# The last stage of a two-layer tower: loops of two batches, a split maximum in bf16, and a new order of the work

### What is the reference?

```python
def _L1_attn_ref(x, Wq, Wk, Wv, Wo, w_score):
    q, k, v = proj(Wq), proj(Wk), proj(Wv)
    idx_scores = jnp.einsum('bhtd,d->bht', k, w_score)
    _, top_idx = jax.lax.top_k(idx_scores, top_k)
    k_sparse = jnp.take_along_axis(k, idx, axis=2)
    v_sparse = jnp.take_along_axis(v, idx, axis=2)
    scores = jnp.einsum('bhtd,bhkd->bhtk', q, k_sparse) * scale
    attn = jax.nn.softmax(scores, axis=-1)
    out = jnp.einsum('bhtk,bhkd->bhtd', attn, v_sparse)
    ...
    return jnp.einsum('btd,ed->bte', out, Wo)

def _L1_ffn_ref(x, W_r, W_k, W_v, mu_r, mu_k):
    x_prev = jnp.concatenate([jnp.zeros((B, 1, C), x.dtype), x[:, :-1, :]], axis=1)
    xr = mu_r * x + (1.0 - mu_r) * x_prev
    xk = mu_k * x + (1.0 - mu_k) * x_prev
    r = jax.nn.sigmoid(jnp.einsum('btc,dc->btd', xr, W_r))
    k_act = jnp.square(jax.nn.relu(jnp.einsum('btc,dc->btd', xk, W_k)))
    return r * jnp.einsum('btc,dc->btd', k_act, W_v)
...
    h = h + _L1_attn_ref(_layernorm(h, axis=-1), ...)
    h = h + _L1_ffn_ref(_layernorm(h, axis=-1), ...)
```

### What was edited?

TensorE, ScalarE and the DMA queue go over two batches in each turn of their loops (VectorE and GpSimd stay at four). The maxima are split into three bf16 parts by four small VectorE operations behind the reduction, so that the turn of the maxima and the product that takes them off are in bf16; `minus` sums the three parts. The turn of the maxima moves from the end of one TensorE body to the start of the next, ahead of the gathered keys, and its copy on ScalarE likewise. The gathered keys come ahead of the scores less maxima, the keys' copies by parity ahead of the exponentials, and the turn of x moves into the middle of the body, its copy and the two shifted products one batch earlier on ScalarE. VectorE does both mixes right behind the residual, and the choice of keys behind the moments.

```diff
-        minus = tmp("minus", [P, KT, 2, TOPK, 2])
+        pick3 = tmp("pick3", [P, 2])
+        minus = tmp("minus", [P, KT, 2, TOPK, 2], BF16)
...
-        mx = tmp("mx", [P, 4, 32])
-        mxT = tmp("mxT", [P, P])
+        mx = tmp("mx", [P, 2, 4, 8])
+        mxp = tmp("mxp", [P, 4, 4, 8], BF16)
+        mxT = tmp("mxT", [P, P], BF16)
...
+        psX = psD[:].bitcast(BF16)
...
-                over_four(sp, body)
+                over_batches(sp, body, 4, 2)
...
                 def largest_turned(at):
                     wait(pe, S["mx_ready"], at.count(1, 1))
                     wait(pe, S["aT_ready"], at.count(1))
-                    turn(psD[:, 0:P], mx[:].rearrange("p s x -> p (s x)"), G.ident[:]).then_inc(S["mx_turned"], 1)
+                    turn(psX[:, 0:P], mxp[:].rearrange("p s c x -> p (s c x)"), G.identb[:]).then_inc(S["mx_turned"], 1)
...
                 def x4_turned(at):
                     wait(pe, S["x4_ready"], at.count(1, 1))
-                    wait(pe, S["rv_ready"], at.count(1))
+                    wait(pe, S["kr_ready"], at.count(1))
...
                 def receptance(at):
                     wait(pe, S["xm_ready"], at.count(2, 1))
+                    wait(pe, S["rv_ready"], at.count(1))
...
                 def mixed(at):
                     wait(pe, S["ka_ready"], at.count(1, 1))
+                    wait(pe, S["xp_ready"], at.count(1, 2), NB)
...
                 def body(at):
                     near = around(at)
                     if 0 in near:
-                        scores_less_largest(at)
+                        largest_turned(at)
                     if 1 in near:
                         gather_keys(near[1])
+                    if 0 in near:
+                        scores_less_largest(at)
                     if -2 in near:
                         receptance(near[-2])
...
                     if -2 in near:
                         keys(near[-2])
                     if 1 in near:
+                        scores(near[1])
+                    if -1 in near:
+                        x4_turned(near[-1])
+                    if 1 in near:
                         gather_values(near[1])
-                        scores(near[1])
                     if -2 in near:
                         mixed(near[-2])
                     if 0 in near:
                         attention_out(at)
-                    if 1 in near:
-                        largest_turned(near[1])
-                    if -1 in near:
-                        x4_turned(near[-1])
...
-                over_four(pe, body)
+                over_batches(pe, body, 4, 2)
...
                 def body(at):
                     near = around(at)
-                    if -2 in near:
-                        x4_copied(near[-2])
-                        shifted(near[-2], 0)
-                        shifted(near[-2], 1)
+                    if 0 in near:
+                        largest_copied(at)
+                    if 1 in near:
+                        kept_keys(near[1])
                     if 0 in near:
                         exps(at)
-                    if 1 in near:
-                        kept_keys(near[1])
                     if -2 in near:
                         squashed(near[-2])
                         rectified(near[-2])
                         squares(near[-2])
+                    if -1 in near:
+                        x4_copied(near[-1])
+                        shifted(near[-1], 0)
+                        shifted(near[-1], 1)
                     if 1 in near:
                         kept_values(near[1])
-                        largest_copied(near[1])
...
-                over_four(act, body)
+                over_batches(act, body, 4, 2)
...
                 def largest(at):
                     wait(dve, S["s_summed"], at.count(1, 1))
+                    steps.after(v.tensor_reduce(mx[:, 0].rearrange("p s (x h) -> p s x h", h=2),
+                                                psS[:].rearrange("p s (x j h) -> p s x h j", j=TOPK, h=2), AX.X, ALU.max))
+
+                def largest_parts(at):
                     wait(dve, S["mx_turned"], at.count(1))
-                    v.tensor_reduce(mx[:, :, 0:8].rearrange("p s (x h) -> p s x h", h=2),
-                                    psS[:].rearrange("p s (x j h) -> p s x h j", j=TOPK, h=2), AX.X, ALU.max).then_inc(S["mx_ready"], 1)
+                    steps.after(v.tensor_copy(mxp[:, :, 0], mx[:, 0]))
+                    steps.after(v.tensor_tensor(mx[:, 1], mx[:, 0], mxp[:, :, 0], ALU.subtract))
+                    steps.after(v.tensor_copy(mxp[:, :, 1], mx[:, 1]))
+                    v.tensor_tensor(mxp[:, :, 2], mx[:, 1], mxp[:, :, 1], ALU.subtract).then_inc(S["mx_ready"], 1)
...
                 def body(at):
                     near = around(at)
                     if -1 in near:
                         residual(near[-1])
+                    if -2 in near:
+                        mixes(near[-2], 0)
+                        mixes(near[-2], 1)
+                    if -1 in near:
+                        moments3(near[-1])
                     if 2 in near:
                         select(near[2])
-                    if -2 in near:
-                        mixes(near[-2], 0)
-                    if -1 in near:
-                        moments3(near[-1])
-                    if -2 in near:
-                        mixes(near[-2], 1)
                     if -1 in near:
                         norm3(near[-1])
                     if 0 in near:
                         normalised(at)
                     if 1 in near:
                         largest(near[1])
+                        largest_parts(near[1])
                     if -2 in near:
                         finished(near[-2])
...
-                        steps.after(v.tensor_scalar(minus[:, kt, hg], pick[:, r0:r0 + 2].unsqueeze(1).broadcast_to([P, TOPK, 2]),
+                        steps.after(v.tensor_tensor(pick3[:], pick[:, r0:r0 + 2], pick[:, 8 + r0:8 + r0 + 2], ALU.add))
+                        steps.after(v.tensor_tensor(pick3[:], pick3[:], pick[:, 16 + r0:16 + r0 + 2], ALU.add))
+                        steps.after(v.tensor_scalar(minus[:, kt, hg], pick3[:].unsqueeze(1).broadcast_to([P, TOPK, 2]),
                                                     -1.0, None, ALU.mult))
```

More of the change, by code:

```diff
@@ L1859, in _ @@
                 scores(At(0))
-                largest_turned(At(0))
-                over_four(pe, body)
+                over_batches(pe, body, 4, 2)
                 body(At(NB))
@@ L1887, in largest_copied @@
                     wait(act, S["less_summed"], at.count(1))
-                    a.copy(mxT[:], psD[:, 0:P]).then_inc(S["mxT_ready"], 1)
+                    a.copy(mxT[:], psX[:, 0:P]).then_inc(S["mxT_ready"], 1)
                 def exps(at):
@@ L1945, in _ @@
                 kept_values(At(0))
-                largest_copied(At(0))
-                over_four(act, body)
+                over_batches(act, body, 4, 2)
                 body(At(NB))
@@ L2066, in _ @@
                         r0 = 4 * kt + 2 * hg
-                        steps.after(v.tensor_scalar(minus[:, kt, hg], pick[:, r0:r0 + 2].unsqueeze(1).broadcast_to([P, TOPK, 2]),
+                        steps.after(v.tensor_tensor(pick3[:], pick[:, r0:r0 + 2], pick[:, 8 + r0:8 + r0 + 2], ALU.add))
+                        steps.after(v.tensor_tensor(pick3[:], pick3[:], pick[:, 16 + r0:16 + r0 + 2], ALU.add))
+                        steps.after(v.tensor_scalar(minus[:, kt, hg], pick3[:].unsqueeze(1).broadcast_to([P, TOPK, 2]),
                                                     -1.0, None, ALU.mult))
                 steps.after(v.tensor_copy(head_sum[:], parity[:, 1, :].unsqueeze(2).broadcast_to([P, 2, HD])))
-                steps.after(v.memset(mx[:], 0.0))
+                steps.after(v.memset(mxp[:], 0.0))
                 v.memset(xp[:, :, 0:1], 0.0).then_inc(S["init"], 1)
@@ L2074, in _ @@
                 largest(At(0))
+                largest_parts(At(0))
                 over_four(dve, body, [steps])
```

### Where does the old version spend its time?

One profiled execution on the slowest core, in us unless ns is written; L12 is line 12 of the kernel. 1 busy time (PEld: TensorE's weight loads), 2 busy tenths in 40 slices (PEclk: granted clock), 3 DMA queues, 4 the chain that ended last, 5 costly groups with the idle time before them and its releaser, 6 DMA issues. The chain is left out here.

```text
span 3624.8 us, 104271 instructions
## 1 busy us (share of the span) xinstructions
PE 3151.9 (87%) x38291; PEld 2517.5 (69%) x38291; DVE 2823.3 (78%) x5429; ACT 2132.1 (59%) x3298; POOL 514.3 (14%) x346
## 2 busy tenths in 40 slices
PE   1799999999899788788879999994599999999998
PEld 1455655665788677577668888884477777777776
DVE  8577777777666899888868888887777777777775
ACT  1688888888455677688844444452244444444444
POOL 1000000000000577500001111110011111111111
PEclk6799999999999999999989999997699999999999
DMA  1211111111577788788867767762223323333331
GB/s 57 64 47 46 51 47 46 50 48 47 214 257 256 271 320 321 271 324 321 322 224 245 243 241 246 245 238 108 76 99 107 107 89 107 94 102 107 95 101 57
DMA packets 191592, 571.60 MB, mean 158 GB/s; under 512 B 21793, under 2 KB 60066, under 8 KB 191394
## 3 DMA queue, kind: packets, MB, share of 16 engines
q1 hardware_dynamic: 191394, 568.55, 44.8%
HBM read 278.01 MB, written 290.46 MB: 157 GB/s over the span
## 5 line engine op out<-in xcount | busy, mean ns | idle before, releaser
L741 ACT ACTIVATE a_e<-a0ps_scores 128x768 f32<-128x768 f32 x512 | 386.8, 807 | 63.6 <-PE a0ps_scores L628 59.3
L896 PE MATMUL pps_ps<-p_xhl,w_upT_hi 128*128 128x256 f16 x1536 | 257.9, 274 | 64.0 <-DVE p_xhl L911 63.8
L2002 DVE RECIPROCAL b_rec<-bps_sums 128x512 f32<-128x512 f32 x64 | 214.9, 3358 | 126.4 <-issue 117.8
L896 PE MATMUL sps_ps<-s_xhl,w_upT_hi 128*128 128x256 f16 x1536 | 257.9, 274 | 58.6 <-DVE s_xhl L911 58.6
L1348 PE MATMUL dps_down<-w_downT_hi,d_ohl 128*128 128x256 f16 x1536 | 275.8, 275 | 15.1 <-DVE d_ohl L1492 15.1
L896 PE MATMUL gps<-g_xhl,w_gateT_hi 128*128 128x256 f16 x1536 | 254.7, 274 | 13.4 <-DVE g_xhl L911 13.4
L1136 POOL TENSOR_TENSOR s_gs<-s_gi,s_sq 128x1536 int32<-128x1536 int32 x64 | 221.3, 3457 | 103.8 <-DVE s_sq L1115 103.8
L643 PE MATMUL a0ps_values<-a_e,a_xv 128*32 128x256 f32 (+1 forms) x4096 | 220.4, 333 | 0.2 <-ACT a_e L741 0.2
L896 PEld LDWEIGHTS pps_ps<-p_xhl,w_upT_hi 128*128 128x128 f16 x1536 | 146.1, 98 | 98.2 <-ACT p_ui L1209 49.1
L1348 PE MATMUL dps_down<-w_downT_lo,d_ohl 128*128 128x256 f16 x768 | 211.1, 275 | 0.0
L896 PEld LDWEIGHTS sps_ps<-s_xhl,w_upT_hi 128*128 128x128 f16 x1536 | 148.2, 98 | 90.4 <-issue 59.7
(11 more groups left out here) (270 smaller groups left out, 8560.7 us busy)
## 6 DMA issues: line engine op xcount, KB each, us to landing
gate_dram<-g_gate SPq DMA_DIRECT2D x64, 768.0 KB, 3.6
s_gate<-gate_dram SPq DMA_DIRECT2D x64, 768.0 KB, 4.9
gated_dram<-s_gs SPq DMA_DIRECT2D x64, 768.0 KB, 3.6
p_gs<-gated_dram SPq DMA_DIRECT2D x64, 768.0 KB, 5.0
prod_dram<-p_prod SPq DMA_DIRECT2D x64, 768.0 KB, 3.7
d_prod<-prod_dram SPq DMA_DIRECT2D x64, 768.0 KB, 5.8
kv_dram<-d_kv SPq DMA_DIRECT2D x64, 768.0 KB, 3.6
b_kv<-kv_dram SPq DMA_DIRECT2D x64, 768.0 KB, 5.5
```

Source lines behind the costliest of these rows:

```text
L741: a.activation(e[:, n % 4], psS[:, 2 * pr:2 * pr + 2, 0:384], ACT.Exp, scale=ATT_SCALE).then_inc(S["exp_ready"], 1)
L896: ins = mm(out[:, t], w[:, dh, t * P:(t + 1) * P], x[:, dh, :], start=n == 0, stop=n == 3 * DH - 1)
L2002: steps.after(v.reciprocal(rec[:], psD[:]))
```

### How long did it take before?

| what | value |
|---|---|
| median of 3 runs | 3623.25 us (3622.71 to 3626.46) |
| the profiled execution's own time | 3626.54 us |
| its span | 3624.8 us |
| busy over the span: TensorE, VectorE, ScalarE, GpSimd | 87%, 78%, 59%, 14% |
| granted TensorE clock, mean | 0.958 |
| copy of the turned maxima (L1888), first to last of 64 | 2581.2 to 3579.1 us |
| TensorE busy in each 120 us from 2640 to 3600 us, mean | 114.50 us |
| VectorE and ScalarE busy in the same, mean | 92.88 and 54.70 us |
| matmul records of one batch, last stage (15,680 in 64 batches) | 245 |
| matmul records of one batch, first attention stage (two batches to a turn) | 354 |

### What did the forecast say?

TensorE was taken to bound the last stage; from 3623 us, 45 us for reloads at loop turns and 22 us for shorter batches came off, giving 3556 us, range 3528 to 3588.

### What happened to the run time?

The kernel now needs 2.6% less time.

The changed kernel took 3528.89 us (3528.0 to 3530.27) against 3624.76 us (medians of four runs each): 0.9736 of the time before, 95% interval 0.9719 to 0.9753, or 96 us less. The profiled execution has a span of 3526.6 us and a mean granted clock of 0.962. The copies of the turned maxima (turned is transposed), one for each of 64 batches, run from 2582.6 to 3485.2 us, 902.6 us; before they took 997.9 us. The first copy starts within 1.4 us of where it did before, so the gain lies in the last stage, and 95.3 us of it between these two copies.

The account below looks back on a forecast made before the run.

Parts of the forecast that it names:

- both terms of the sum, 45 and 22 us: Last stage: 45 us saved at loop turns, and 22 us from batches shortened by 0.35 us, 64 times.
- the ring over VectorE: Last stage: VectorE steps and TensorE work wait on each other in a cycle, about 14.5 us, holding batches at 14.6 us.
- the reload of TensorE's loop: Last stage: the four-batch loop loads instructions again at its turns; a loop of two would not, saving 45 us.
- the stands ahead of one line, 34.5 us: TensorE's idle put down to "issue" ahead of L1770, the scores, taken as 34.5 us for 14 turns.
- The strongest way to slower: Loop of two also reloaded, 15 more turns at some 3 us, batches staying 14.95 us: 3668 us; any slowdown 0.06.
- 0.35: Microseconds saved per batch inside a loop turn of the last stage, from 14.95 to 14.6 us, 22 us over 64 batches.
- 0.5 us off TensorE's work: Bf16 for the maxima's correction halves two short groups, L1776 and the turn of the maxima: 0.5 us less a batch.
- the forecast's second term: Inside the last stage's batches, bf16 maxima bring 14.6 us a batch, 0.35 x 64 = 22 us less.

### Why was the prediction right?

The forecast was 3556 us, between 3528 and 3588; 3528.89 us lies at the lower edge. Direction and mechanisms held; both terms of the sum, 45 and 22 us, were too small, and one step, the ring over VectorE, was wrong.

**The main cause is the reload of TensorE's loop, 59 of the 96 us.** The forecast gave 45 us to it. With TensorE's loop alone set from four batches to two, the kernel before fell from 3627.95 to 3568.94 us, 59 us, and with TensorE's loop alone set back to four, the kernel after rose from 3528.89 to 3605.28 us. In both the instruction packets in the stage went and came with it: 93 in 600 us before, none with two batches, 96 with four again. Only the size of this term failed: it was built on the stands ahead of one line, 34.5 us, which it took for 14 turns where the trace has 13 stands, and 10 us for the rest. In the trace the rest is 22 us: the 13 long batches took 57 us beyond 14.95 us each, 4.4 us a turn, since five of the stands are followed by a second one, 4.6 us together, and nine by work at a lower granted clock (a mean of 0.71 over 5.8 us in one turn). The strongest way to slower, that a loop of two would be reloaded as well and 3668 us result, did not come.

The Trainium skill, "Runtime: NRT & Kernel Launch", section "Instruction fetch mechanics", says that TensorE's instruction memory is 128 KiB, refilled in blocks of 16 KiB, and that a taken branch to a target outside the current window of two blocks must fetch that block before it goes on. The trace agrees on the block: 93 packets carried 1.52 MB, 16.3 KB each. At about 64 us a turn that is some 10 packets, or 160 KB, for a loop of four, and by estimate half of it for a loop of two, so the two lie on either side of the stated 128 KiB. On the window of two blocks the runs differ: the loop of two, five blocks by this estimate, turned for 600 us without one packet.

**Inside the batch the bf16 product gives 0.61 us, not 0.35.** The forecast took 0.5 us off TensorE's work and then let a ring over VectorE hold the batch at 14.6 us. TensorE's work fell from 14.95 to 14.34 us a batch, all of it in the scores less maxima: from the start of that group to the next group 1.97 us before (3068.25 to 3070.22) and 1.35 after (3084.36 to 3085.71). First the two starts before, then the timeline after:

```profile
3068.25 0.71 PE L1770 MATMUL bps_scores<-b_qT,b_kbd 32*128 32x256 f32 x8
...
3070.22 0.85 PE L1725 MATMUL bps_keys<-b_sel,b_kv 128*32 128x128 bf16 x48
```

```profile
3083.57 0.85 PE L1728 MATMUL bps_keys<-b_sel,b_kv 128*32 128x128 bf16 x48
3084.36 0.71 PE L1773 MATMUL bps_scores<-b_qT,b_kbd 32*128 32x256 f32 x8
3084.89 0.29 PE L1779 MATMUL bps_scores<-b_mxT,b_minus 32*128 32x128 bf16 x8
3085.01 0.67 PE L1773 MATMUL bps_scores<-b_qT,b_kbd 32*128 32x256 f32 x8
3085.49 0.29 PE L1779 MATMUL bps_scores<-b_mxT,b_minus 32*128 32x128 bf16 x8
3085.71 1.99 PE L1818 MATMUL bps_ffn<-w_rT,b_xm 128*128 128x256 f32 x8
```

With four-byte maxima put back in the kernel after, the batch took 15.00 us and the kernel 3570.22 us, so in the new order this part is worth 41 us.

**The ring was mis-sized: that is the step that was wrong.** The forecast had a chain that closes on itself every batch: VectorE's reciprocal, product, reduction and small steps, and TensorE's way from the turn of the maxima back to the values, 14.5 us with hand-overs, as long as TensorE's own work. The small steps were put at 1.3 us; from the end of the reduction to their own they took 0.88:

```profile
3075.35 3.36 DVE L2014 RECIPROCAL b_rec<-bps_sums 128x512 f32<-128x512 f32 x1 [0.56 <-DVE b_x L494]
...
3078.19 0.66 PE L1810 MATMUL bps_ffn<-ident,b_x 128*128 128x128 f32 x4
...
3079.35 2.28 DVE L2000 TENSOR_REDUCE b_mx<-bps_scores 128x32 f32<-128x2048 f32 x1
...
3082.32 0.19 DVE L2009 TENSOR_TENSOR b_mxp<-b_mx,b_mxp 128x32 bf16<-128x32 f32 x1
3082.43 0.68 DVE L2049 SCALAR_TENSOR_TENSOR b_rv<-b_th,bps_ffn 128x512 f32<-128x512 f32 x1
...
3083.43 0.22 PE L1765 MATMUL bps_sums<-identb,b_mxp 128*128 128x128 bf16 x1
...
3089.69 3.36 DVE L2014 RECIPROCAL b_rec<-bps_sums 128x512 f32<-128x512 f32 x1 [0.40 <-DVE b_x L494]
```

The reciprocal starts at 3075.35 and the maxima are ready at 3082.51, 7.16 us; from the turn at 3083.43 to the next reciprocal at 3089.69 are 6.26. That is 13.4 us, and 0.9 us pass between the two, hand-over included, so the ring has slack and TensorE's 14.34 us set the pace. Leaving three of the four small steps out of the kernel after changed nothing: 3529.39 us.

**What the forecast did not see is why the order was changed.** Its sum has no term for the new order. With four-byte maxima none is needed: 3570.22 us in the new order, 3568.94 in the old one with TensorE's loop of two. With bf16 maxima it decides: the same loops and the same maxima in the old order took 3591.48 us, 63 us more than the kernel after and 22 us more than the old order with four-byte maxima and TensorE's loop of two. So it is partly luck that the forecast's second term has the right sign: the move that turned a loss into a gain was in the change, but not in the reasoning. In the old order the last VectorE step of the channel mix, which empties the PSUM pair for the turn of x (its transposition on TensorE), comes behind the small steps, and from the turn of x to the receptance a chain of copy, shifted product and mix takes 3.23 us, longer than the work TensorE has left beside it; TensorE waits 27.7 us for the mix and 15.9 us for the pair in the stretch from 2640 to 3500 us. The new order turns x in the middle of the body before (3078.19 us, with the receptance at 3085.71), and the pair is freed for it by ScalarE's copy of the keys in place of VectorE's last step; in the stretch from 2640 to 3470 us no wait of TensorE is left. Which of its several moves suffices was not tried.

### What carries over to other kernels?

A batch that is longer than the others at every turn of a hardware loop, with "issue" ahead of it and instruction packets in the DMA queues, was here the sign of a loop too long to be kept: try less unrolling before anything is rewritten. Take its price from the pace of the batches (what the long batches take beyond the usual one, added up), not from the idle of one line. And when work is taken off the bounding engine, look for chains that ran hidden beside just that work: here 0.6 us saved on TensorE were worth 41 us only with the order that moved such a chain away, and lost 22 us without it.

### What did the runs show of the hardware?

- Twice as many turns of the loop, with no instruction packet loaded, cost nothing that can be seen: with two batches a turn TensorE was busy in 120.00 of 120 us in each of six windows from 2640 to 3360 us, with the granted clock at 1.00.
- The stands at a turn were followed by work at a granted clock below 1.00 in nine of 13 turns in the old order, and in all 13 in the new one: a group of four-byte products of 1.99 us took 3.51 us in a turn of the old order and 2.89 us in one of the new, where the granted clock of the stretch was about 0.7. The stands alone are therefore not the whole price: the same reload cost 4.4 us a turn in the old order and 5.9 us in the new one.
- The stands fell at different places in the two orders. The old body stopped ahead of its first group and, in five of 13 turns, again after 31 records of the gathered keys; the new one with its loop put back to four stopped in every turn ahead of its first group (1.06 us in the turn shown) and again after 13 records of the gathered keys (2.12 us). What sets the place was not tried.
